# Weight rounding spread over five groups of an attention stage, and VectorE's own order for the first round of the feed-forward stage behind it

## The chip, the core and the metric

The kernel runs on one core of a Trainium2 chip. Five engines work side by side, each through its own queue in program order: TensorE (PE: matmuls and transposes into PSUM banks), VectorE (DVE), ScalarE (ACT), GpSimd (POOL) and SyncE (SP, here the DMA issuer). They are kept in order by semaphores alone: an instruction that produces something adds to a counter, and the one that needs it waits for a value. The metric is device time in microseconds (us) of one execution; lower is better. A difference below about 1% of this kernel's time can't be told from no change.

## The reference

Two layers over `x` of shape (32, 128, 128) and a context of shape (32, 77, 96). Each layer is a cross-attention and a feed-forward network, each added to `x`. The change touches the first layer and the preparation of both layers' weights:

```
x = x + cross_attention_0(layernorm(x), ctx, mask)      # 2 heads; keys: 77 context + 128 own
x = x + ffn_0(layernorm(x))
x = x + cross_attention_1(layernorm(x), ctx)            # 1 head
x = x + ffn_1(layernorm(x))

ffn_0:  scale = 1 / clip(mean(|w|), 1e-5);  wq = clip(round(w * scale), -1, 1) / scale   # three weights
        xq = clip(round(x * 127 / max|x| per token)) ...
        y  = bitlinear(silu(bitlinear(x, w_gate)) * bitlinear(x, w_up), w_down)
ffn_1:  per block of 32 weights: s = max(max|w| / 7, 1e-12);  w = clip(round(w / s), -8, 7) * s
```

## The kernel before

`x` lies whole in SBUF as `X` (128 tokens in the partitions, 32 items of 128 channels). The work goes over 8 groups (NG = 8) of 4 items (GT = 4), and each engine has its own hand-written list of operations. There is no scheduler: the order in the source is the order on the engine.

**First attention.** A software pipeline: `step(n, s)` does group n's scores, softmax and weighted values (`cur`), group n+1's normalisation, keys, queries and values (`front`), and the rest of group n-1 (`prev`). On VectorE a step begins with `normalise(n + 1)` (L1596: four tensor_scalar from `X` to `xh`), a small maximum (L1614), the copy of the last transposed probabilities (L1644) and `context_affine(n + 1)` (L1606, which makes `c0`, the operand of the context keys). TensorE transposes `xh` (L528) and multiplies the context keys (L536, needs `c0`). Late in a step TensorE runs `context_values` (L587). ScalarE computes the inverse deviation of groups 2 to 7 once, at the end of step 0 (L1098, L1101), and VectorE waits for it (`rstd_ready`) before `normalise(2)`.

GpSimd adds the output bias to a group of `X` (`add_output_bias(n)`, L350, a tensor_tensor) as soon as `normalise(n)` has read that group. Beside this it prepares the weights of both feed-forward stages, in place. Layer 0's three ternary weights: scaled and rounded (L377), floored (L380), capped (L383). Layer 1's three blockwise weights: divided (L366), rounded (L370), scaled back (L373). All 18 instructions stand in one piece, between the biases of groups 1 and 2. What they need comes from VectorE, between its steps 0 and 1: the block maxima (L1741, three reductions), their scale and inverse (L1744, L1745), and the ternary scales (L1747 to L1751).

**Between the stages.** The last attention group (7) is drawn together with the first feed-forward group (0). The ternary weights are transposed by TensorE there, the blockwise ones in rounds 3 to 5 of the feed-forward stage.

**First feed-forward stage.** GpSimd normalises group m (`f0_normalised`, L414, L417) and makes its integers (`f0_x_integers`, L425, L428), in one buffer `xh`, so that group m+1 starts when the integers of m are done. VectorE finds the maximum of each token (`f0_x_max`, L1770), its scale and inverse (L1776, L1781; the integers wait for the inverse) and the token scales (L1786). Then for each of the four items j of group n: TensorE `gate_up` (L735, L736), ScalarE `gate_silu` (L1263), VectorE `f0_hidden` (the product, L1795) and `f0_hidden_max` (L1799); for each pair of items scale, inverse and output scale (L1807, L1813, L1817), ScalarE `hidden_quantised` (L1271), TensorE's transposes (L753), ScalarE `hidden_T` (L1280), TensorE `down` (L764), VectorE `f0_residual` (L1824). `f0_step(n)` is one round of this, with the token maximum, scale and inverse of group n+2 in it. In round 0 it also holds the residual of attention group 7 (L1664), which TensorE waited for, by `x_added`, before any `gate_up` of items 2 and 3.

## Time and profile before

| | us |
|---|---|
| median of 3 runs | 462.43 (459.49 to 462.55) |
| the profiled execution, as timed | 463.4 |
| its span in the trace | 461.6 |
| TensorE matmul busy | 329.8 (71%) |
| VectorE busy | 362.4 (79%) |
| ScalarE busy | 306.1 (66%) |
| GpSimd busy | 118.1 (26%) |
| VectorE and issue in the chain that ended last | 25% and 13% |

No engine is busy all the time, so the shares alone bound nothing: the stages have different limits. By the trace the first attention with its eight groups lies at about 27 to 175 us, the first feed-forward stage at about 175 to 270, the second attention to about 320, and the second feed-forward stage behind it. Times of rows are us from the span's start. The granted TensorE clock is given as a share of 2.4 GHz: 1.00 is 2.4 GHz and 0.50 is 1.2 GHz.

### The profile page before, as it was taken

How to read it: one execution, taken by the hardware profiler on the slowest of the kernel's cores; microseconds unless marked ns; L12 is line 12 of the kernel's file. 1: busy time of each engine (PE TensorE's matmuls, PEld its weight loads, DVE VectorE, ACT ScalarE, POOL GpSimd, SP SyncE). 2: the span in 40 equal slices, each digit the busy share in tenths (PEclk: the TensorE clock that was granted, in tenths of full speed). 3: DMA queues.
4: the chain of work that ended last, by engine and by line, in shares of the span. 5: the costliest groups of instructions: out<-in, count | busy, mean ns of one | idle time of the engine just before them, and what ended most of it. 6: DMA issues, size and time to landing. Idle time of an engine off the chain costs nothing.

```text
span 461.6 us, 6417 instructions
## 1 busy us (share of the span) xinstructions
PE 329.8 (71%) x1995; PEld 242.1 (52%) x1995; DVE 362.4 (79%) x917; ACT 306.1 (66%) x536; POOL 118.1 (26%) x147
## 2 busy tenths in 40 slices
PE   0578899999999978566677689986999520000696
PEld 0446778878878967244344367774444100000396
DVE  5868858777877854888987766997587899999964
ACT  1476465675685664588877786798888994694170
POOL 2031298011011333333448349900000001000000
PEclk9999979999999995767765779999999975555799
DMA  6540000000000000000000000000000000000033
GB/s 159 142 135 2 0 1 1 1 1 1 1 1 0 4 0 1 0 2 0 2 1 1 0 2 0 2 2 0 0 1 1 0 0 0 0 1 0 0 92 91
DMA packets 16183, 7.51 MB, mean 16 GB/s; under 512 B 4948, under 2 KB 16022, under 8 KB 16151
## 3 DMA queue, kind: packets, MB, share of 16 engines
q1 hardware_dynamic: 15111, 6.59, 5.5%
q10 hardware_dynamic: 1040, 0.52, 0.4%
q8 instruction: 16, 0.26, 0.2%
q14 instruction: 16, 0.13, 0.1%
HBM read 5.02 MB, written 2.10 MB: 15 GB/s over the span
## 4 chain that ended last, share of the span: by engine, by line
PE 46%; DVE 25%; issue 13%; ACT 12%; POOL 1%; DMA 1%; POOLq 0%; ACTq 0%; DVEq 0%
PE bank L1015 6%; PE bank L1041 5%; PE bank L603 3%; ACT arena L1271 3%; DVE bst L1675 2%; DVE umaxs L2067 2%; DVE arena L2084 2%; PE bank L544 2%; DVE xh L1596 2%; PE bank L635 2%; PE bank L634 2%; PE bank L764 2%; PE bank L890 2%; PE bank L587 2%; PE bank L559 2%
## 5 line engine op out<-in xcount | busy, mean ns | idle before, releaser
L1048 PE MATMUL bank<-wgT,wuT 128*128 128x512 bf16 x16 | 5.0, 482 | 57.2 <-DVE arena L2120 57.2
L1502 ACT ACTIVATE scratch<-arena,magic_cols,scales 128x1536 f32<-128x1536 f32 x14 | 23.0, 1663 | 23.8 <-DVE scales L2022 9.9
L479 POOL PARTITION_ALL_REDUCE amax<-pmax x5 | 3.3, 654 | 131.1 <-DVE pmax L2108 40.1
L1175 ACT ACTIVATE arena<-bank 128x256 f32<-128x256 f32 x32 | 12.3, 384 | 35.8 <-PE bank L620 35.8
L1048 PEld LDWEIGHTS bank<-wgT,wuT 128*128 128x128 bf16 x16 | 1.8, 117 | 60.7 <-issue 59.9
L1263 ACT ACTIVATE arena<-bank,arena 128x512 f32<-128x512 f32 x32 | 21.8, 684 | 15.7 <-PE bank L736 15.5
L753 PE MATMUL bank<-ident,arena 128*128 128x128 f16 x128 | 16.5, 272 | 20.5 <-ACT arena L1271 19.8
L1165 ACT ACTIVATE arena<-bank,arena 128x205 f32<-128x205 f32 x64 | 29.8, 522 | 0.4 <-DVE arena L1635 0.4
L1459 ACT ACTIVATE arena<-bank 128x512 f32<-128x512 f32 x48 | 26.7, 592 | 4.7 <-PE bank L1015 4.7
L603 PE MATMUL bank<-arena 128*128 128x205 f32 x128 | 28.4, 346 | 0.0
L350 POOL TENSOR_TENSOR X<-X,bo_all 128x512 f32<-128x512 f32 x8 | 10.2, 1279 | 71.0 <-DVE xh L1596 64.3
L635 PE MATMUL bank<-arena 77*128 77x65 f32 x128 | 26.2, 288 | 0.0
L1015 PE MATMUL bank<-XT,wu1T 128*128 128x512 f32 x48 | 21.8, 601 | 5.5 <-ACT arena L1459 5.5
L753 PEld LDWEIGHTS bank<-ident,arena 128*128 128x128 f16 x128 | 9.6, 117 | 30.2 <-ACT arena L1271 29.5
L1271 ACT ACTIVATE arena<-scratch,magic_cols,arena 128x512 f16<-128x512 f32 x32 | 24.2, 806 | 1.4 <-DVE arena L1813 1.4
L634 PE MATMUL bank<-arena 128*128 128x65 f32 x128 | 24.7, 277 | 0.0
L1614 DVE TENSOR_SCALAR arena<-bank 128x308 f32<-128x308 f32 (+2 forms) x24 | 10.6, 442 | 17.8 <-PE bank L553 16.3
L603 PEld LDWEIGHTS bank<-arena 128*128 128x128 f32 x128 | 21.3, 191 | 3.4 <-issue 3.3
L1041 PE MATMUL bank<-wd1T,scratch 128*128 128x128 f32 x192 | 22.4, 278 | 0.8 <-DVE scratch L2156 0.8
L1041 PEld LDWEIGHTS bank<-wd1T,scratch 128*128 128x128 f32 x192 | 21.8, 192 | 1.7 <-DVE scratch L2156 1.3
L1795 DVE TENSOR_TENSOR scratch<-arena,bank 128x512 f32<-128x512 f32 x32 | 21.4, 672 | 1.0 <-ACT arena L1263 1.0
L634 PEld LDWEIGHTS bank<-arena 128*128 128x128 f32 x128 | 21.2, 204 | 1.8 <-issue 1.4
(271 smaller groups left out, 1119.9 us busy)
## 6 DMA issues: line engine op xcount, KB each, us to landing
out_x<-X SPq DMA_DIRECT2D x8, 256.0 KB, 2.3
X<-in_x SPq DMA_DIRECT2D x3, 512.0 KB, 5.4
X<-in_x ACTq DMA_DIRECT2D x1, 512.0 KB, 5.5
arena<-in_ctx SPq DMA_DIRECT2D x2, 231.0 KB
arena<-in_ctx SPq DMA_DIRECT2D x1, 462.0 KB
XT<-in_L_ffn_w_gate SPq DMA_DIRECT2D x1, 256.0 KB, 5.3
XT<-in_L_ffn_w_up SPq DMA_DIRECT2D x1, 256.0 KB, 5.2
XT<-in_L_ffn_w_down SPq DMA_DIRECT2D x1, 256.0 KB, 5.3
```

Source lines behind the costliest of these rows:

```text
L603: mm(o[:, h, :], lhsT=qh[s][:, h, j * 128:(j + 1) * 128], rhs=keys[s][:, j, :], start=(h == 0), stop=False)
L634: mm(o, lhsT=PTL[j % 2][:, h, :], rhs=VL[s][:, j, h, :], start=True, stop=False)
L635: last = mm(o, lhsT=PTC[j % 2][:, h, :], rhs=VC[s][:, j, h, :], start=False, stop=True)
L753: last = tp(o[:, (p * F0C + c) * 128:(p * F0C + c + 1) * 128], hq[p][:, c * 128:(c + 1) * 128], ident16[:])
L1015: last = mm(PS[2 + F1C * s + c][:], lhsT=w[:, c * 128:(c + 1) * 128], rhs=XT[:, bass.ds(n * TOK, TOK)], start=True, stop=True)
L1041: last = mm(PS[s][:, j * 128:(j + 1) * 128], lhsT=quant[s][:, c, j * 128:(j + 1) * 128], rhs=wd1T[:, c, :], start=(c == 0), stop=(c == F1C ...
L1165: last = f(P[j % 2][:, h, :], sc[:, h, :], ACT.Exp, bias=nb[:, j, h:h + 1], scale=fq[s][:, j, h:h + 1])
L1263: f(silu[p], PS[p][:], ACT.Silu, scale=token_scales[n % 3][:, 0, j:j + 1]).then_inc(sig("f0_silu_ready"), 1)
L1271: f(hq[p], hid[j], ACT.Identity, bias=magic_cols[:, 0:1], scale=hinv[:, j:j + 1]).then_inc(sig("f0_hq_ready"), 1)
L1459: f(h[:, c, bass.ds(n * TOK, TOK)], PS[2 + F1C * s + c][:], ACT.Copy).then_inc(sig(copied), 1)
L1502: f(tmp[s], GATE[:, :, bass.ds(n * TOK, TOK)], ACT.Identity, bias=MC, scale=scale).then_inc(sig(name), 1)
L1795: v.tensor_tensor(hid[j], silu[p], PS[2 + p][:], ALU.mult).then_inc(sig("f0_h_ready"), 1)
```

## The change

Two things are moved, and nothing is added to the arithmetic.

1. GpSimd's 18 rounding instructions no longer stand in one piece. The ternary ones come first, three behind each of the biases of groups 2, 3 and 4 (the first three also wait for the ternary scales), then the blockwise ones behind the biases of groups 5 and 6. The code waits for the block inverses before the bias of group 5. VectorE makes the ternary scales between steps 1 and 2, the first block maximum between steps 2 and 3, and the other two with scale and inverse between steps 3 and 4.
2. VectorE has `f0_first_step` for round 0 of the feed-forward stage. TensorE and ScalarE do item 2 of group 0 before the second transpose of integers, and TensorE's waits for the third ternary weight and for group 7's residual move from in front of item 2 to the two `down` operations that need them.

```diff
--- before.py
+++ after.py
@@ -361,29 +361,53 @@
             terns = (wg_n, wu_n, wd_n)
+
+            def tern_rounded(i):
+                pool.tensor_scalar(terns[i], terns[i], winv[:, i:i + 1], MAGIC, ALU.mult, ALU.add
+                                   ).then_inc(sig("tern_step"), 1)
...
+            def tern_floored(i):
+                pool.wait_ge(sig("tern_step"), i + 1)
+                pool.tensor_scalar(terns[i], terns[i], MAGIC, -1.0, ALU.subtract, ALU.max).then_inc(sig("tern_step"), 1)
...
+            def tern_capped(i):
+                pool.wait_ge(sig("tern_step"), i + 4)
+                pool.tensor_scalar(tern[i], terns[i], 1.0, None, ALU.min).then_inc(sig("tern_ready"), 1)
...
+            def block_divided(i):
+                pool.tensor_tensor(blocks[i], blocks[i], binv[:, i, :].unsqueeze(2).to_broadcast([128, F1C * NBK, BLOCK]),
+                                   ALU.mult).then_inc(sig("block_step"), 1)
+            add_output_bias(2)
+            pool.wait_ge(sig("winv_ready"), 1)
+            for i in range(3):
+                tern_rounded(i)
+            add_output_bias(3)
+            for i in range(3):
+                tern_floored(i)
+            add_output_bias(4)
+            for i in range(3):
+                tern_capped(i)
             pool.wait_ge(sig("binv_ready"), 1)
-            for i, w in enumerate(blocks):
-                pool.tensor_tensor(w, w, binv[:, i, :].unsqueeze(2).to_broadcast([128, F1C * NBK, BLOCK]), ALU.mult
-                                   ).then_inc(sig("block_step"), 1)
...
-            pool.wait_ge(sig("winv_ready"), 1)
-            for i, w in enumerate(terns):
-                pool.tensor_scalar(w, w, winv[:, i:i + 1], MAGIC, ALU.mult, ALU.add).then_inc(sig("tern_step"), 1)
...
-            for n in range(2, NG):
-                add_output_bias(n)
+            add_output_bias(5)
+            for i in range(3):
+                block_divided(i)
+            add_output_bias(6)
+            for i in range(3):
+                block_rounded(i)
+            for i in range(3):
+                block_scaled(i)
+            add_output_bias(7)
...
                 pe.wait_ge(sig("f0_hqT_ready"), pair_count(n, r))
+                if tile_count(n, j) == 1:
+                    pe.wait_ge(sig("wT_copied"), 3)
+                if tile_count(n, j) == 2:
+                    pe.wait_ge(sig("x_added"), NG + 1)
                 if tile_count(n, j) > 2:
...
@@ -798,7 +826,8 @@
 
             def f0_step(n, s):
 
-                gate_up(n, s, 2)
+                if n >= 1:
+                    gate_up(n, s, 2)
...
@@ -855,9 +884,8 @@
             pe.wait_ge(sig("x_added"), NG)
             gate_up(0, 0, 1)
             output_projection(z)
+            gate_up(0, 0, 2)
             x_int_transposed(1)
-            pe.wait_ge(sig("x_added"), NG + 1)
-            pe.wait_ge(sig("wT_copied"), 3)
             for n in range(NG - 2):
                 f0_step(n, n % 2)
...
-                gate_silu(n, s, 2)
+                if n >= 1:
+                    gate_silu(n, s, 2)
                 gate_silu(n, s, 3)
...
             gate_silu(0, 0, 0)
             copy_ot(z)
             gate_silu(0, 0, 1)
+            gate_silu(0, 0, 2)
             integer_xT(1, 1)
@@ -1734,15 +1764,15 @@
             step(-1, 1, prev=False, cur=False)
             step(0, 0, prev=False)
 
-            dve.wait_ge(sig("wf1_loaded"), 16 * 3)
             blocks = [w.rearrange("p c (b k) -> p (c b) k", k=BLOCK) for w in (wg1_n, wu1_n)]
             blocks.append(wd1_n.rearrange("p (b k) -> p b k", k=BLOCK))
-            for i, w in enumerate(blocks):
-                nc.vector.tensor_reduce(bmax[:, i, :], w, AX.X, ALU.max, apply_absolute_value=True
+
+            def block_maxima(i):
+                nc.vector.tensor_reduce(bmax[:, i, :], blocks[i], AX.X, ALU.max, apply_absolute_value=True
                                         ).then_inc(sig("bmax_ready"), 1)
-            dve.wait_ge(sig("bmax_ready"), 3)
-            small(nc.vector.tensor_scalar(bmax, bmax, 1.0 / 7.0, 1e-12, ALU.mult, ALU.max))
-            nc.vector.reciprocal(binv, bmax).then_inc(sig("binv_ready"), 1)
+
+            dve.wait_ge(sig("rstd_ready"), 2)
+            step(1, 1)
             dve.wait_ge(sig("wsum_ready"), 1)
             small(nc.vector.tensor_scalar(wscale[:], wsum, 1.0 / (F0 * D), 1e-5, ALU.mult, ALU.max))
             small(nc.vector.reciprocal(winv, wscale[:]))
...
-            dve.wait_ge(sig("rstd_ready"), 2)
-            for n in range(1, NG - 1):
+            step(2, 0)
+            dve.wait_ge(sig("wf1_loaded"), 16 * 3)
+            block_maxima(0)
+            step(3, 1)
+            block_maxima(1)
+            block_maxima(2)
+            dve.wait_ge(sig("bmax_ready"), 3)
+            small(nc.vector.tensor_scalar(bmax, bmax, 1.0 / 7.0, 1e-12, ALU.mult, ALU.max))
+            nc.vector.reciprocal(binv, bmax).then_inc(sig("binv_ready"), 1)
+            for n in range(4, NG - 1):
                 step(n, n % 2)
...
+            def f0_first_step():
+
+                f0_hidden(0, 0)
+                f0_hidden_max(0, 0)
+                f0_hidden(0, 1)
+                residual(NG - 1)
+                f0_hidden_max(0, 1)
+                f0_hidden_scale(0, 0)
+                f0_hidden(0, 2)
+                f0_hidden_inverse(0, 0)
+                f0_hidden_max(0, 2)
+                f0_output_scale(0, 0)
+                f0_x_max(2)
+                f0_hidden(0, 3)
+                f0_x_scale(2)
+                f0_hidden_max(0, 3)
+                f0_x_inverse(2)
+                f0_hidden_scale(0, 1)
+                f0_token_scales(2)
+                f0_hidden_inverse(0, 1)
+                f0_residual(0, 0)
+                f0_output_scale(0, 1)
+                f0_residual(0, 1)
+                new_moments(NG - 1, 1)
+
...
                     f0_x_max(n + 2)
                 f0_hidden_max(n, 0)
                 f0_hidden(n, 1)
-                if n == 0:
-                    residual(NG - 1)
                 if front:
                     f0_x_scale(n + 2)
...
-                if n == 0:
-                    new_moments(NG - 1, 1)
-                else:
-                    new_moments(n - 1, 2)
+                new_moments(n - 1, 2)
...
             f0_token_scales(1)
-            for n in range(NG - 1):
+            f0_first_step()
+            for n in range(1, NG - 1):
                 f0_step(n)
```

GpSimd's order, from the bias of group 1 on. `XT` holds the weights here and `X` with `bo_all` is a bias. Before:

```order
L350 TENSOR_TENSOR X<-X,bo_all 128x512
L366 TENSOR_TENSOR XT<-XT,arena 128x384 x3
L370 TENSOR_SCALAR XT<-XT 128x384 x3
L373 TENSOR_TENSOR XT<-XT,arena 128x384 x3
L377 TENSOR_SCALAR XT<-XT,arena 128x512 x3
L380 TENSOR_SCALAR XT<-XT 128x512 x3
L383 TENSOR_SCALAR XT<-XT 128x512 x3
L350 TENSOR_TENSOR X<-X,bo_all 128x512 x6
```

and changed:

```order
L350 TENSOR_TENSOR X<-X,bo_all 128x512 x2
L366 TENSOR_SCALAR XT<-XT,arena 128x512 x3
L350 TENSOR_TENSOR X<-X,bo_all 128x512
L371 TENSOR_SCALAR XT<-XT 128x512 x3
L350 TENSOR_TENSOR X<-X,bo_all 128x512
L375 TENSOR_SCALAR XT<-XT 128x512 x3
L350 TENSOR_TENSOR X<-X,bo_all 128x512
L378 TENSOR_TENSOR XT<-XT,arena 128x384 x3
L350 TENSOR_TENSOR X<-X,bo_all 128x512
L383 TENSOR_SCALAR XT<-XT 128x384 x3
L388 TENSOR_TENSOR XT<-XT,arena 128x384 x3
L350 TENSOR_TENSOR X<-X,bo_all 128x512
```

The bias of group 2 is now in front of all rounding, and each later bias has at most six rounding instructions before it.

VectorE's order at the start of round 0 of the feed-forward stage, from the first product on. Before:

```order
L1795 TENSOR_TENSOR scratch<-arena,bank 128x512 [waits f0_silu_ready]
L1770 TENSOR_REDUCE arena<-xh 128x4 [waits f0_xh_ready]
L1799 TENSOR_REDUCE arena<-scratch 128x1 [waits f0_h_ready]
L1795 TENSOR_TENSOR scratch<-arena,bank 128x512 [waits f0_silu_ready]
L1664 TENSOR_TENSOR X<-X,bank 128x512 [waits xb_ready,y_ready]
L1776 TENSOR_SCALAR arena<-arena 128x8 [waits f0_scale_step]
L1799 TENSOR_REDUCE arena<-scratch 128x1 [waits f0_h_ready]
L1781 RECIPROCAL arena<-arena 128x4 [waits f0_scale_step]
```

and changed (L1833 is the product, L1837 its maximum, L1694 the residual of group 7, L1808 the token maximum of group 2):

```order
L1833 TENSOR_TENSOR scratch<-arena,bank 128x512 [waits f0_silu_ready]
L1837 TENSOR_REDUCE arena<-scratch 128x1 [waits f0_h_ready]
L1833 TENSOR_TENSOR scratch<-arena,bank 128x512 [waits f0_silu_ready]
L1694 TENSOR_TENSOR X<-X,bank 128x512 [waits xb_ready,y_ready]
L1837 TENSOR_REDUCE arena<-scratch 128x1 [waits f0_h_ready]
L1845 SCALAR_TENSOR_TENSOR arena<-arena 128x2 [waits f0_hmax_ready,f0_ag_ready]
L1833 TENSOR_TENSOR scratch<-arena,bank 128x512 [waits f0_silu_ready]
L1851 RECIPROCAL arena<-arena 128x2 [waits f0_hscale_step]
L1837 TENSOR_REDUCE arena<-scratch 128x1 [waits f0_h_ready]
L1855 TENSOR_TENSOR arena<-arena 128x2
L1808 TENSOR_REDUCE arena<-xh 128x4 [waits f0_xh_ready]
```

The token maximum of group 2, second in line before, now stands behind three products and their maxima, behind the residual, and behind the inverse that releases ScalarE's quantising of items 0 and 1.

## Rows read from the trace of the kernel before

**Rows 1.** Busy time by engine (PE, PEld, DVE, ACT, POOL), granted clock, DMA; two stretches.
```profile
54.95:75.20 20.25, 18.40 (x107) 15.03 (x107) 14.21 (x43) 10.46 (x24) 20.25 (x18) 0.83 0.00 1
...
93.00:109.76 16.76, 16.69 (x121) 14.36 (x119) 13.12 (x44) 11.23 (x27) 1.27 (x1) 1.00 0.01 1
```

**Rows 2.** Chain that ended last: start, length, what it was; steps 1 to 3.
```profile
58.66 1.03 PE bank L536 x2
...
70.51 0.89 PE bank L587 x8
...
78.92 0.79 PE bank L536 x2
...
88.30 0.89 PE bank L587 x8
...
95.67 0.79 PE bank L536 x2
```

**Rows 3.** VectorE in order of time (start, length, then engine), steps 0 to 1.
```profile
52.33 1.46 DVE L1741 TENSOR_REDUCE arena<-XT 128x12 f32<-128x384 f32 x3
...
54.34 0.10 DVE L1747 TENSOR_SCALAR wscale<-arena 128x3 f32<-128x3 f32 x1
...
54.95 2.54 DVE L1596 TENSOR_SCALAR xh<-X,moments,rstd 128x128 f32<-128x128 f32 x4
...
57.81 0.42 DVE L1606 TENSOR_SCALAR arena<-cT,v_L_xattn_ln_x_g,v_L_xattn_ln_x_b 96x308 f32<-96x308 f32 x1
```

**Rows 4.** ScalarE in order of time, end of step 0.
```profile
54.69 0.22 ACT L1101 ACTIVATE rstd<-rln 128x24 f32<-128x24 f32 x1
```

**Rows 5.** TensorE in order of time (in brackets: idle before, releaser), steps 1 and 3.
```profile
57.54 1.11 PE L528 MATMUL bank<-ident,xh 128*128 128x128 f32 x4 [1.85 <-DVE xh L1596]
...
95.00 0.60 PE L528 MATMUL bank<-ident,xh 128*128 128x128 f32 x4
```

**Rows 6.** GpSimd in order of time, steps 1 to 3.
```profile
54.50 2.41 POOL L366 TENSOR_TENSOR XT<-XT,arena 128x384 f32<-128x384 f32 x3 [10.46 <-DVE arena L1745]
56.89 4.64 POOL L370 TENSOR_SCALAR XT<-XT 128x384 f32<-128x384 f32 x3
...
63.90 2.03 POOL L377 TENSOR_SCALAR XT<-XT,arena 128x512 f32<-128x512 f32 x3
...
75.95 1.30 POOL L350 TENSOR_TENSOR X<-X,bo_all 128x512 f32<-128x512 f32 x1
...
94.17 1.27 POOL L350 TENSOR_TENSOR X<-X,bo_all 128x512 f32<-128x512 f32 x1 [15.48 <-DVE xh L1596]
```

**Rows 7.** VectorE in order of time, starts of steps 2 and 3.
```profile
75.21 2.13 DVE L1596 TENSOR_SCALAR xh<-X,moments,rstd 128x128 f32<-128x128 f32 x4
...
93.00 1.08 DVE L1596 TENSOR_SCALAR xh<-X,moments,rstd 128x128 f32<-128x128 f32 x4
...
94.41 1.21 DVE L1606 TENSOR_SCALAR arena<-cT,v_L_xattn_ln_x_g,v_L_xattn_ln_x_b 96x308 f32<-96x308 f32 x1
```

**Rows 8.** VectorE in order of time, round 0 of the feed-forward stage.
```profile
179.97 0.68 DVE L1795 TENSOR_TENSOR scratch<-arena,bank 128x512 f32<-128x512 f32 x1
184.42 0.69 DVE L1770 TENSOR_REDUCE arena<-xh 128x4 f32<-128x512 f32 x1 [3.77 <-POOL xh L417]
...
195.44 0.65 DVE L1795 TENSOR_TENSOR scratch<-arena,bank 128x512 f32<-128x512 f32 x1
...
206.46 0.65 DVE L1795 TENSOR_TENSOR scratch<-arena,bank 128x512 f32<-128x512 f32 x1
```

**Rows 9.** GpSimd in order of time, the same round.
```profile
187.79 1.04 POOL L425 TENSOR_TENSOR xh<-xh,arena 128x512 f32<-128x512 f32 x1 [3.40 <-DVE arena L1781]
```

**Rows 10.** TensorE in order of time, the same round.
```profile
180.70 2.07 PE L651 MATMUL bank<-woT,arena 128*128 128x128 f32 x8
```

**Rows 11.** ScalarE in order of time, the same round.
```profile
188.02 0.69 ACT L1263 ACTIVATE arena<-bank,arena 128x512 f32<-128x512 f32 x1 [4.10 <-PE bank L736]
...
191.67 1.11 ACT L1280 ACTIVATE arena<-bank,magic_cols 128x1024 bf16<-128x1024 f16 x1 [0.70 <-PE bank L753]
```

More of the change, by code:

```diff
@@ L381, in _ @@
-            for i, w in enumerate(terns):
-                pool.wait_ge(sig("tern_step"), i + 4)
-                pool.tensor_scalar(tern[i], w, 1.0, None, ALU.min).then_inc(sig("tern_ready"), 1)
-            for n in range(2, NG):
-                add_output_bias(n)
+            def tern_rounded(i):
[4 more added lines that the diff above has]
+                pool.tensor_scalar(terns[i], terns[i], MAGIC, -1.0, ALU.subtract, ALU.max).then_inc(sig("tern_step"), 1)
@@ new lines, in tern_capped, with block_rounded @@
+            def tern_capped(i):
[4 more added lines that the diff above has]
+                                   ALU.mult).then_inc(sig("block_step"), 1)
+            def block_rounded(i):
+                pool.wait_ge(sig("block_step"), i + 1)
+                pool.tensor_scalar(blocks[i], blocks[i], MAGIC, MAGIC, ALU.add, ALU.subtract
+                                   ).then_inc(sig("block_step"), 1)
@@ new lines, in block_scaled @@
+            def block_scaled(i):
+                pool.wait_ge(sig("block_step"), i + 4)
+                pool.tensor_tensor(blocks[i], blocks[i], bmax[:, i, :].unsqueeze(2).to_broadcast([128, F1C * NBK, BLOCK]),
+                                   ALU.mult).then_inc(sig("block_ready"), 1)
+            add_output_bias(2)
[5 more added lines that the diff above has]
+                tern_floored(i)
```

16 lines of the change are left out of this document (2 added, 14 removed).

## The prediction

> **What bounds the kernel now.** I read the table of busy time by stretches first, then the chain that ended last, then each engine's list in order of time around the two places that the change touches. "Step" is a step of the first attention, "round" one of the feed-forward stage.
>
> In a regular attention step TensorE is the bound. In the 16.76 us of step 3 its matmuls are busy for 16.69, VectorE for 13.12, ScalarE for 11.23 [rows 1]. So work moved on VectorE or GpSimd costs nothing there until it makes TensorE wait, and the list shows how far it is from that: `xh` is complete at 93.00 + 1.08 = 94.08, while TensorE comes to its transpose (L528) at 95.00, so `xh` has 0.9 us to spare. The operand of the context keys (L1606) is complete at 94.41 + 1.21 = 95.62 and its matmul (L536) starts at 95.67, so that one has nothing [rows 2, 5, 7].
>
> Steps 1 and 2 are not regular. From L536 to L587 step 1 takes 70.51 - 58.66 = 11.85 us, step 2 88.30 - 78.92 = 9.38. From L587 to the next L536 it is 78.92 - 70.51 = 8.41 and then 95.67 - 88.30 = 7.37 [rows 2]. The stretch with the slow step has a granted clock of 0.83, against 1.00 later [rows 1]: about 0.34 x 20.25 = 6.9 us of it at 1.2 GHz. Before it the engine had sat idle for 1.85 us, waiting for `xh` [rows 5].
>
> In round 0 of the feed-forward stage VectorE waits 3.77 us, in front of its second instruction, for GpSimd's group 2, and the round takes 195.44 - 179.97 = 15.47 us, the next one 206.46 - 195.44 = 11.02 [rows 8].
>
> **The change, part by part.**
>
> *VectorE's weight statistics out of the gap between steps 0 and 1.* They fill 52.33 to 54.95: 2.01 us for the block maxima and inverse, 0.61 for the ternary scales [rows 3]. But `normalise(2)` also waits for ScalarE's inverse deviations, which end at 54.69 + 0.22 = 54.91 [rows 4], so taking them out gains nothing: the normalisation still starts at about 54.95, after an idle VectorE.
>
> *GpSimd's burst out of that place.* Three tensor_tensor of GpSimd run from 54.50 to 56.91 beside that normalisation, which takes 2.54 us where 1.08 is normal [rows 3, 6, 7]. Without them `xh` is complete at 56.03 instead of 57.49. TensorE ran dry at 57.54 - 1.85 = 55.69, so its gap shrinks from 1.85 to 0.34. The bias of group 2 now comes right behind the normalisation as in later steps, and there L536 follows the end of `xh` by 95.67 - 94.08 = 1.59. L536 thus starts at 57.6 instead of 58.66: **gain 1.0**.
>
> *The clock.* With a gap of 0.34 and then one of 1.1 in front of L536 I expect the clock to stay at 2.4 GHz, as it does in step 2, where the gap in front of L536 is there too. Then L536 to L587 takes 9.38 and not 11.85: **gain 2.47**. The unknown has two ends in rows: 2.47, or 0 if it falls all the same. I take 2.47, because step 2 is the nearest row to what step 1 becomes.
>
> *Start of step 2.* Before, the bias of group 2 was late and ran at 75.95 into the normalisation (2.13 us instead of 1.08) [rows 6, 7], one cause of the 8.41 against 7.37. Now the ternary scales (0.61) stand there and the first three roundings (L377, 2.03 us [rows 6]) run beside the normalisation. `xh` has 0.9 us to spare, so 0.61 is hidden. The bias of group 3 comes only behind these roundings, when L1606 is already done. That one takes 0.42 with no tensor_tensor of GpSimd beside it (at 57.81, under L370) and 1.21 with one (at 94.41, under L350) [rows 3, 6, 7]. So +0.61 and -0.79 leave L1606 in time, and the 8.41 becomes 7.37: **gain 1.04**.
>
> The weighing here is whether GpSimd's tensor_scalar also holds VectorE up. L1606 ran in its normal 0.42 beside L370, so I take 0. The other end is that it does as L366 did, and adds up to one third of it for each rounding: 2.54 - 1.08 = 1.46 over three, of which 0.3 is hidden, so up to 1.2 lost. The Trainium skill speaks for that end: "SBUF — State Buffer", section "SBUF: two separate sides", says that VectorE and GpSimd hold a shared port pair for a whole instruction and the other is blocked, with no exception for GpSimd's tensor_scalar. The row at 57.81 disagrees with it. By the rule the sum would be some 1.2 us smaller.
>
> *Start of step 3.* One block maximum, 1.46 / 3 = 0.49. The bias of group 4 follows `xh` as it does now, so the whole chain shifts: `xh` still has time, L1606 has none. **Loss 0.45.** The floors (L380) run behind the bias, under VectorE work that reads PSUM.
>
> *Start of step 4.* Two maxima, scale and inverse: 2.01 - 0.49 = 1.52, on a chain with no time to spare. **Loss 1.5**, as a gap of 0.6 in front of L528 and one of 0.9 in front of L536.
>
> *Steps 4 to 6.* The divisions (2.41) follow the bias of group 5 and the rest that of group 6. GpSimd idles 15.48 us between two biases [rows 6], and no series is longer than 4.64 + 2.4 = 7.1, so no bias becomes late. Beside the divisions VectorE has only small instructions, which TensorE needs more than a microsecond later: 0. No weight is late: the last is ready at some 135, the first use is in round 3, behind 206.
>
> Attention: 1.0 + 2.5 + 1.0 - 0.45 - 1.5 = **2.6**.
>
> *Round 0.* With the new order nothing but ScalarE's silu and the residual holds VectorE. The output projection ends at 180.70 + 2.07 = 182.77 [rows 10], and gate/up of item 2 stands directly behind it instead of behind the residual. Its silu can start at about 183.6 instead of 188.02 [rows 11]. From there to `hidden_T` (L1280) it was 191.67 - 188.02 = 3.65; one copy of integers (0.69, as the silu) now stands between: 183.6 + 3.65 + 0.69 = 187.9, so 3.75 earlier. That is the path to the first residuals and the end of the round: 195.44 - 3.75 = 191.7.
>
> What is late next is GpSimd. Group 2's token maximum is taken at some 185.8 instead of 184.42, behind four more VectorE instructions, but then without the old pieces between. From the silu's end at 184.3 I count five long instructions at about 0.6 (the spacing of 512-element ones here), one of 0.68 and small ones, 3.6 us: the inverse is there at 187.9, against 187.79 before [rows 9]. GpSimd then needs four passes of 1.04 with small gaps, 4.4 us, to bring group 3 at 192.3. VectorE wants it behind the first product of round 1, 191.7 + 0.6 = 192.3. So it just fits. **Gain 3.7**, of which I take 3.6. Ends: 0 if GpSimd or the half clock eats it; 15.47 - 11.02 = 4.45 at most, a regular round [rows 8].
>
> Both terms are on one chain to the end, through stages that the change leaves alone. Sum: 2.6 + 3.6 = 6.2 us. The profiled execution took 463.4, so it becomes 457.2. The median of 462.43 is 1.0 below that, so I forecast **456.2** for the median.
>
> **The rivals.**
>
> *A. The clock falls once more in the attention* (chance 0.17), in step 1 all the same or at the new gaps of step 4, 0.6 and 0.9 us. For it: 1.85 us was enough before step 1. Against: each new gap is shorter. Price 2.47: gain 3.7, time 458.7.
>
> *B. Round 0 gives little* (0.13). The wait for group 2 moves to group 3, or TensorE at 1.2 GHz (its 2.07 us projection is at that clock) holds the silu. Against: the count above, which leaves no wait. Gain 2.6 to 3.5, time about 459.5.
>
> *C. GpSimd's tensor_scalar blocks VectorE* (0.08), by the rows of L366: 1.2 less, gain 5.0, time 457.4.
>
> *D. Slower* (0.05). The gaps of step 4 pull the clock down, and it doesn't come back for steps 4 to 6, where TensorE is the bound. In step 1, 6.9 us at 1.2 GHz cost 2.47, so a whole step of 16.76 costs 6.0. Two such steps turn the gain of 6.2 into a loss of 5.8: 468.2. It decides from one step on. Against it: in step 1 the clock came back within that step.
>
> *E. Only the order changes* (0.05): a wait that I don't see keeps both places as they are, 462.4.
>
> **How the numbers follow.** The forecast has 0.52, A 0.17, B 0.13, C 0.08, D 0.05, E 0.05. A difference of 1% is 4.6 us, about what a measurement of this kernel tells from no change. Faster by over 1% is below 457.8. That is most of the forecast (0.48 of 0.52, given that the three runs shown differ by 3 us among themselves), of C (0.06) and a piece of A (0.05), together 0.59. Slower by over 1% is D, 0.05. The rest is 0.36. The range reaches from the forecast with a full round gained and the clock kept (456.2 - 0.9, and 1.5 for the spread of runs), 453.8, to A and B with it, 460.6. It leaves out D, E and edges of B, under 0.2.
>
> **What would show it.** Right: in step 1 the clock stays at 1.00 and L536 to L587 takes about 9.4; `normalise(2)` takes 1.1 us but starts no earlier relative to ScalarE's deviations; the 8.4 is 7.4; L536 of step 4 comes some 2.6 earlier than its old time; round 0 takes 11.8 instead of 15.5, with no wait over 0.5 for GpSimd. Wrong: a second stretch of half clock between steps 1 and 6, L1606 longer than 0.5 in step 2, or a wait of some microseconds for GpSimd in round 1.

## The result, and the profile after

The changed kernel takes 458.75 us in the median (457.45 to 460.09, 20 runs), the kernel before 463.32 (459.3 to 465.91, 20 runs): ratio 0.9931 [0.9906, 0.9955]. By the ratio that is a gain of 3.2 us and by the medians one of 4.6, where I had forecast 6.2: a small gain, under 1%. The time of 458.75 lies in the range given and on the place of rival A (458.7), but by another cause, as will be seen. The profiled execution took 460.06, nearly the longest of the 20, with a span of 458.1 (before 463.4 and 461.6). Here and below the medians are over all runs, while the ratios leave out runs over 1.5% above the fastest of the same kernel, which matters for the feed-forward part alone (3 and 4 of its 6 runs are left out).

The table of busy time by stretches, for steps 1 and 2 of the changed kernel and the ways between them, answers to [rows 1, 2]. Columns: busy time of PE, PEld, DVE, ACT and POOL, then granted clock.

```profile
57.46:66.68 9.22, 9.22 (x56) 7.28 (x57) 6.86 (x19) 7.61 (x18) 0.00 (x0) 1.00 0.01 2
66.68:76.08 9.40, 7.68 (x64) 7.06 (x63) 8.04 (x29) 3.10 (x11) 3.55 (x5) 1.00 0.00 1
76.08:88.66 12.58, 12.58 (x56) 9.25 (x57) 6.92 (x19) 8.40 (x18) 5.54 (x3) 0.73 0.00 1
88.66:96.65 7.99, 7.47 (x65) 7.08 (x64) 6.66 (x25) 3.01 (x10) 1.50 (x2) 1.00 0.00 0
```

The chain of the changed kernel, for [rows 2]; L560 are the context's keys, L611 its values:

```profile
57.46 0.79 PE bank L560 x2
...
66.85 0.89 PE bank L611 x8
...
76.08 0.79 PE bank L560 x2
...
88.82 0.89 PE bank L611 x8
...
96.65 0.79 PE bank L560 x2
...
106.03 0.89 PE bank L611 x8
...
114.08 0.79 PE bank L560 x2
```

and of the kernel before, behind its [rows 2]:

```profile
105.06 0.89 PE bank L587 x8
...
112.42 0.79 PE bank L536 x2
```

The chain gives the values 0.16 to 0.17 us later than TensorE's own list does, and the keys of step 1 before 0.21 later, so two times are compared only within one view. By the chain, step 1 starts at 57.46 (forecast 57.6) and stays at full clock: 66.85 - 57.46 = 9.39 us to the context's values, where the kernel before had 11.85. Then comes what I had not forecast: 9.23 us to step 2 instead of 7.37 (before 8.41), and a step 2 of 12.74 us (9.38 before), at a mean clock of 0.73. In this execution the half clock only changed its place.

VectorE in order of time, starts of steps 1, 2 and 4 of the changed kernel, for [rows 3, 7]; L1626 is the normalisation, L1636 the context keys' operand:

```profile
54.77 1.12 DVE L1626 TENSOR_SCALAR xh<-X,moments,rstd 128x128 f32<-128x128 f32 x4 [2.53 <-ACT rstd L1129]
72.18 2.33 DVE L1626 TENSOR_SCALAR xh<-X,moments,rstd 128x128 f32<-128x128 f32 x4
74.82 1.21 DVE L1636 TENSOR_SCALAR arena<-cT,v_L_xattn_ln_x_g,v_L_xattn_ln_x_b 96x308 f32<-96x308 f32 x1
...
113.60 0.43 DVE L1636 TENSOR_SCALAR arena<-cT,v_L_xattn_ln_x_g,v_L_xattn_ln_x_b 96x308 f32<-96x308 f32 x1
```

GpSimd in the same kernel, for [rows 6]; L366 is now the scaled rounding (a multiplication by a column and an addition), L371 the floor:

```profile
55.96 1.27 POOL L350 TENSOR_TENSOR X<-X,bo_all 128x512 f32<-128x512 f32 x1 [12.00 <-DVE xh L1626]
72.37 2.06 POOL L366 TENSOR_SCALAR XT<-XT,arena 128x512 f32<-128x512 f32 x3 [15.14 <-DVE scale_consts L1781]
74.59 1.26 POOL L350 TENSOR_TENSOR X<-X,bo_all 128x512 f32<-128x512 f32 x1 [0.16 <-DVE xh L1626]
75.83 5.79 POOL L371 TENSOR_SCALAR XT<-XT 128x512 f32<-128x512 f32 x3
...
113.42 1.73 POOL L350 TENSOR_TENSOR X<-X,bo_all 128x512 f32<-128x512 f32 x1 [12.56 <-DVE xh L1626]
```

In step 1 the normalisation is short again and starts when ScalarE's deviations are there, 0.18 earlier than before: the 2.6 us of statistics had indeed cost nothing there. In front of step 2 it takes 2.33 us, beside three scaled roundings from 72.37 to 74.43. The bias of group 3 waits for `xh` and so begins at 74.59, just ahead of L1636 at 74.82, which takes 1.21, its long time. In step 4 it is the other way round: L1636 at 113.60 takes 0.43, and the bias beside it (from 113.42) takes 1.73 instead of 1.27. There GpSimd paid.

TensorE of the changed kernel, for [rows 5]: the transposes of `xh` (L552) and the context's keys (L560) at both starts.

```profile
55.94 0.65 PE L552 MATMUL bank<-ident,xh 128*128 128x128 f32 x4 [0.43 <-DVE xh L1626]
57.46 0.79 PE L560 MATMUL bank<-arena,wkvT 96*128 96x308 f32 x2 [0.87 <-DVE arena L1636]
...
74.56 0.66 PE L552 MATMUL bank<-ident,xh 128*128 128x128 f32 x4 [0.85 <-DVE xh L1626]
76.08 0.79 PE L560 MATMUL bank<-arena,wkvT 96*128 96x308 f32 x2 [0.87 <-DVE arena L1636]
```

Behind the second pair of gaps, from 77.2 to 84.0, the granted clock is 0.52 in the mean and 0.50 (1.2 GHz) up to 83.2.

VectorE in rounds 0 and 1 of the feed-forward stage, for [rows 8]; L1833 is the product, L1808 the token maximum, L1862 the residual (of L1833 only the first of each round):

```profile
179.70 0.68 DVE L1833 TENSOR_TENSOR scratch<-arena,bank 128x512 f32<-128x512 f32 x1
...
184.46 0.68 DVE L1808 TENSOR_REDUCE arena<-xh 128x4 f32<-128x512 f32 x1
...
190.23 0.65 DVE L1833 TENSOR_TENSOR scratch<-arena,bank 128x512 f32<-128x512 f32 x1
191.12 0.69 DVE L1808 TENSOR_REDUCE arena<-xh 128x4 f32<-128x512 f32 x1 [0.23 <-POOL xh L441]
...
196.23 0.35 DVE L1862 SCALAR_TENSOR_TENSOR X<-bank,arena,X 128x128 f32<-128x128 f32 x1 [2.25 <-PE bank L792]
...
202.70 0.65 DVE L1833 TENSOR_TENSOR scratch<-arena,bank 128x512 f32<-128x512 f32 x1
```

The wait of 3.77 us for GpSimd is gone. Round 0 takes 190.23 - 179.70 = 10.53 us (before 15.47), round 1 12.47 (before 11.02), both 23.00 against 26.49.

The path through it, for [rows 10, 11]: the output projection, ScalarE's silu of item 2 and its `hidden_T`.

```profile
179.97 1.16 PE L675 MATMUL bank<-woT,arena 128*128 128x128 f32 x8 [0.26 <-ACT arena L1209]
...
181.59 0.69 ACT L1291 ACTIVATE arena<-bank,arena 128x512 f32<-128x512 f32 x1 [1.10 <-PE bank L760]
...
185.87 1.12 ACT L1308 ACTIVATE arena<-bank,magic_cols 128x1024 bf16<-128x1024 f16 x1 [0.49 <-PE bank L777]
```

The projection ran at full clock (1.16 us, before 2.07), so the silu starts at 181.59, 2.0 ahead of the forecast 183.6.

Where the 3.5 us of span come from, by the first matmul of step 6 (147.59, before 145.93), the first product (179.70, before 179.97) and the first of round 2 (202.70, before 206.46): steps 0 to 6 lose 1.66, the last attention group gives 1.93, rounds 0 and 1 give 3.49, all behind them takes 0.26. The 1.93 is no part of the change: before, the clock was at half from 173.5 to 183.7, and now it wasn't. About 1.0 of the 3.49 has the same source, as experiment 2 shows.

### The profile page after: what moved, and what is told of

It reads as the page before. It is cut to its first block, busy times and chain, and to the rows that moved or that the text cites. A ratio compares the mean times of both kernels' runs of the same rounds, so it can differ in the third digit from the quotient of the medians.

```text
span 458.1 us, 6410 instructions
## 1 busy us (share of the span) xinstructions
PE 324.7 (71%) x1986; PEld 236.7 (52%) x1995; DVE 361.3 (79%) x917; ACT 305.9 (67%) x536; POOL 118.6 (26%) x147
## 4 chain that ended last, share of the span: by engine, by line
PE 46%; DVE 31%; ACT 13%; issue 7%; POOL 1%; DMA 1%; ACTq 0%; DVEq 0%; POOLq 0%
PE bank L1043 6%; PE bank L1069 5%; PE bank L627 3%; DVE scratch L1833 2%; DVE umaxs L2124 2%; DVE arena L2177 2%; DVE arena L2141 2%; DVE bst L1705 2%; PE bank L568 2%; PE bank L659 2%; DVE omaxs L2124 2%; DVE xh L1626 2%; PE bank L658 2%; ACT arena L1299 2%; PE bank L583 2%
## 5 line engine op out<-in xcount | busy, mean ns | idle before, releaser
L1076 PE MATMUL bank<-wgT,wuT 128*128 128x512 bf16 x15 | 5.9, 578 | 57.6 <-DVE arena L2177 57.6
L659 PE MATMUL bank<-arena 77*128 77x65 f32 x128 | 25.2, 279 | 0.0
L658 PE MATMUL bank<-arena 128*128 128x65 f32 x128 | 23.6, 266 | 0.3 <-DVE arena L1684 0.2
L627 PEld LDWEIGHTS bank<-arena 128*128 128x128 f32 x128 | 21.6, 192 | 4.0 <-issue 3.9
L1833 DVE TENSOR_TENSOR scratch<-arena,bank 128x512 f32<-128x512 f32 x32 | 21.4, 672 | 1.2 <-ACT arena L1291 1.2
L1043 PE MATMUL bank<-XT,wg1T 128*128 128x512 f32 x48 | 22.1, 623 | 0.0
L1837 DVE TENSOR_REDUCE arena<-scratch 128x1 f32<-128x512 f32 x32 | 21.8, 682 | 0.4
```

The lines of the kernel that those rows point to most:

```text
L627: mm(o[:, h, :], lhsT=qh[s][:, h, j * 128:(j + 1) * 128], rhs=keys[s][:, j, :], start=(h == 0), stop=False)
L658: mm(o, lhsT=PTL[j % 2][:, h, :], rhs=VL[s][:, j, h, :], start=True, stop=False)
L659: last = mm(o, lhsT=PTC[j % 2][:, h, :], rhs=VC[s][:, j, h, :], start=False, stop=True)
L1043: last = mm(PS[2 + F1C * s + c][:], lhsT=w[:, c * 128:(c + 1) * 128], rhs=XT[:, bass.ds(n * TOK, TOK)], start=True, stop=True)
L1833: v.tensor_tensor(hid[j], silu[p], PS[2 + p][:], ALU.mult).then_inc(sig("f0_h_ready"), 1)
```

## The experiments

Two questions: what makes the start of step 2 slow, and whether the half clock follows from it; and what the new round 0 gives. For the first I held that the scaled roundings block VectorE; the rivals were the order of the bias, and the statistics' place. For the clock I held that the pair of gaps brings the fall, against chance from one execution to the next. "K to V" is the way from the context's keys to its values within a step, by TensorE's own list, 9.22 at full clock, and "V to K" the way on to the next step, 7.53 in a regular step of the kernel before and 8.58 in front of its step 2; the changed kernel has 9.40 there. All ratios are against the kernel before, run on the same chip.

**1. The attention part alone** (VectorE's order in round 0 as before).

> The attention part of the change alone; round 0 of the feed-forward stage has the order of before. Theory 1 (GpSimd's three roundings with the scale from a column hold VectorE's normalisation of group 3 up, and the gap that this makes lowers TensorE's clock in step 2): normalisation of group 3 takes 2.3 us, L536's counterpart of step 4 comes 1.7 us later than before, granted clock 0.5 for about 7 us in step 2, and the time is 0 to 2 us above before, so the part gains nothing. Theory 2 (the part gains the 2.6 us that were forecast and the loss of the profiled run lies in its own clock pattern): 2 to 3 us below before.

463.24 us, ratio 1.0031 [0.9999, 1.0062]: on its own this part gains nothing. The normalisation in front of step 2 takes 2.32 again, V to K 9.40, and the clock falls again, for 3.4 us, half of what was expected: K to V 10.91.

**2. The feed-forward part alone**, in two series.

> The feed-forward part alone; weights' statistics and rounding as before. Theory 1 (round 0 gives 3.5 us whatever the attention does): 3 to 4 us below before, ratio about 0.992, the whole measured gain of the change. Theory 2 (part of the gain in the changed kernel came from the attention): 1 to 2 us below before.

> The feed-forward part alone once more, since its first six runs lay 9 us apart: theory 3 to 4 us below the kernel before, ratio 0.992; 4 to 9 if its gain is really larger than that of the whole change.

458.53 us, ratio 0.9834 [0.9761, 0.9907], and 460.31, ratio 0.9849 [0.9744, 0.9954]. The intervals are wide, since its runs go from 452.88 to 461.97; by the medians the gains are 4.7 and 3.3 us, as large as that of the whole change. So this part alone gives the measured gain. Both profiled executions (461.97 and 461.12) are among its longest, and no trace is kept of one near 453.

In both, rounds 0 and 1 take 11.5 + 12.5 = 24.0 us against 26.5, where the changed kernel had 10.5 + 12.5. Over the 13 traces here with the new order and no idle matmuls in the rounds, round 0 takes 11.5 in the five that had 6.8 to 10.2 us of half clock in the last attention group, and 10.5 in the eight that had 0 to 3.4. The kernel before had 10.2 there. At a like clock the new order thus gives 15.47 - 11.5 = 4.0 in round 0 and 2.5 over both rounds; the remaining 1.0 of the changed kernel's 3.49 goes with the clock ahead of the rounds. Round 1 took 12.44 to 12.47 in all 13. In the old order it took 11.02 in the kernel before, but 12.13 in kernels 1 and 14, so of the 1.45 that it lengthened by, only 0.3 is sure to be the order's.

**3. The scaled roundings moved behind the bias of group 3**, nothing else.

```diff
             add_output_bias(2)
+            add_output_bias(3)
             pool.wait_ge(sig("winv_ready"), 1)
             for i in range(3):
                 tern_rounded(i)
-            add_output_bias(3)
```

> The change with one move: the three scaled roundings of GpSimd stand behind the bias of group 3 and not in front of it, so that nothing of GpSimd runs beside the normalisation of group 3. Theory 1: that normalisation takes 1.1 us instead of 2.3, the clock stays at 1.00 through step 2, and the kernel is 3 to 4 us faster than the changed one, 6 to 8 below before. Theory 2 (the 0.6 us of ternary scales on VectorE alone lower the clock): the normalisation is short but step 2 still has about 7 us of half clock, and the gain over the changed kernel is about 1 us.

457.24 us (455.6 to 458.47), ratio 0.9905 [0.9866, 0.9944]. VectorE in front of step 2:

```profile
73.56 1.11 DVE L1626 TENSOR_SCALAR xh<-X,moments,rstd 128x128 f32<-128x128 f32 x4
74.99 1.20 DVE L1636 TENSOR_SCALAR arena<-cT,v_L_xattn_ln_x_g,v_L_xattn_ln_x_b 96x308 f32<-96x308 f32 x1
```

The normalisation is back at 1.11, V to K is 76.25 - 68.07 = 8.18 instead of 9.40. So the roundings cost 1.22 there, and the 0.61 of ternary scales are left (8.18 against 7.53). No half clock follows (K to V 9.22). The time is 1.5 us below the changed kernel's, and not the 3 to 4 expected. That speaks against a full fall of the clock in most runs of the changed kernel, unless kernel 3 lost as much elsewhere.

**4. VectorE's statistics back in the gap between steps 0 and 1**, with the roundings spread and the new round 0.

```diff
+            dve.wait_ge(sig("bmax_ready"), 3)
+            small(nc.vector.tensor_scalar(bmax, bmax, 1.0 / 7.0, 1e-12, ALU.mult, ALU.max))
+            nc.vector.reciprocal(binv, bmax).then_inc(sig("binv_ready"), 1)
             dve.wait_ge(sig("wsum_ready"), 1)
...
+            dve.wait_ge(sig("rstd_ready"), 2)
+            for n in range(1, NG - 1):
                 step(n, n % 2)
```

> The change with VectorE's weight statistics back in the gap between steps 0 and 1, where VectorE waits for ScalarE's deviations anyway; GpSimd's rounding stays spread, and the scaled roundings now run in the middle of step 1. Theory 1: no step from 1 to 6 is longer than 16.8 us between its context-key matmuls, clock 1.00 in all of them, and the time is 7.5 to 9 us below before, 4 to 5 below the changed kernel. Rival (the statistics cost the same wherever they stand): no faster than the kernel with the roundings behind the bias.

454.46 us, ratio 0.9868 [0.9803, 0.9933]. V to K in front of steps 2, 3 and 4 is 7.53, 7.53 and 7.30, where the changed kernel has 9.40, 7.99 and 8.21: the statistics in the steps, with what they bring, cost 1.87 + 0.46 + 0.91 = 3.2 us. In the gap they had cost nothing: V to K in front of step 1 is 8.36 with them there and 8.37 without.

**5. As 4, but the old burst in one piece**, only behind the bias of group 2; the cut is against the kernel before, which also gets the new round 0.

```diff
             terns = (wg_n, wu_n, wd_n)
+
+            add_output_bias(2)
             pool.wait_ge(sig("binv_ready"), 1)
...
-            for n in range(2, NG):
+            for n in range(3, NG):
                 add_output_bias(n)
```

> The kernel before with the new round 0 and one more move: the bias of group 2 stands in front of GpSimd's rounding, which stays in one piece behind it; VectorE's statistics where they were. Theory (what had to go was GpSimd beside the normalisation of group 2, and spreading was not needed): step 1 is regular and at full clock, the piece ends at about 79, the bias of group 3 comes late but beside nothing that TensorE waits for soon, and the time is within 1 us of the kernel with the rounding spread and the statistics early. Rival (a piece of 21 us hurts wherever it stands): 2 to 4 us slower than that kernel.

454.33 us, ratio 0.9819 [0.9764, 0.9875], the same as 4. Its step 6 starts at 142.44 (4: 142.54). To give the rounding out over groups was not needed: with one bias in front of it the time is the same.

**6 and 7. Other forms beside the normalisation of group 3**, from kernel 4: the three scaled roundings held back until they ran beside it, and, in 7, the three floors (subtract a constant, maximum with a constant), there with the bias of group 3 behind them. The cut is that of 6.

```diff
             pool.wait_ge(sig("winv_ready"), 1)
+            pool.wait_ge(sig("moments_ready"), NG + 1)
             for i in range(3):
                 tern_rounded(i)
```

> The kernel with the statistics in the early gap, and GpSimd's three scaled roundings (tensor_scalar, multiply by a column and add) held until the end of step 1, so that they run beside the normalisation of group 3, with nothing added on VectorE. Theory 1 (this form blocks VectorE): the normalisation takes about 2.3 us instead of 1.1, step 2 falls to half clock for about 7 us, and step 2 is 3 to 4 us longer than 16.8. Rival (it was the ternary scales on VectorE that made the gap): normalisation 1.1 us, no fall.

> The same, but with the three floors (tensor_scalar with two immediates: subtract, max) beside the normalisation of group 3; the scaled roundings run in the middle of step 1. If only the first form blocks, as the row of L1606 beside L370 said of two immediates: normalisation 1.1 to 1.3 us, step 2 at 16.8 us and clock 1.00. If every instruction of GpSimd that reads SBUF blocks: normalisation up to 1.1 + 3 x 1.9 us, capped by what runs beside it, over 2.3 us, and a fall of the clock.

456.32 us, ratio 0.9857 [0.9791, 0.9923], and 454.67, ratio 0.9828 [0.9767, 0.989]. The normalisation beside the scaled roundings, on VectorE:

```profile
71.84 1.80 DVE L1627 TENSOR_SCALAR xh<-X,moments,rstd 128x128 f32<-128x128 f32 x4
73.97 0.44 DVE L1637 TENSOR_SCALAR arena<-cT,v_L_xattn_ln_x_g,v_L_xattn_ln_x_b 96x308 f32<-96x308 f32 x1
```

and beside the floors, on VectorE:

```profile
73.04 1.40 DVE L1627 TENSOR_SCALAR xh<-X,moments,rstd 128x128 f32<-128x128 f32 x4
74.76 0.59 DVE L1637 TENSOR_SCALAR arena<-cT,v_L_xattn_ln_x_g,v_L_xattn_ln_x_b 96x308 f32<-96x308 f32 x1
```

Scaled roundings add 0.7, floors 0.3, where 1.08 is normal. The overlaps differ: in 6 the roundings ran for 1.5 us of the normalisation (from 72.11), in the changed kernel for 2.06, which added 1.25; in 7 the floors ran for 1.2 us of it (from 73.21; the rest of their 5.8 us came later), and in 5 for all of it, which took 1.47. Per us of overlap the scaled roundings thus add 0.5 to 0.6 and the floors 0.3; the tensor_tensor of [rows 6] added 0.75 (1.46 over 1.96 us). The two forms differ in operand, in operation and in length (0.69 us each against 1.93), and no run parts these. In 6 nothing of it reached TensorE's chain (V to K 7.48, no half clock), because `xh` was ready early and L1637 took its short time: here came what I had counted on, from a normalisation that did not also start late. The expected fall of the clock missed, but TensorE had no gap here that could have brought it.

**8 and 9. The delay without the roundings**: idle reductions in front of `normalise(3)`, two and then three, in kernel 4.

```diff
-            for n in range(1, NG - 1):
+            step(1, 1)
+            for i in range(3):
+                nc.vector.tensor_reduce(idle_out[:, i, :], X[:, B - GT:B, :], AX.X, ALU.max)
+            for n in range(2, NG - 1):
                 step(n, n % 2)
```

> The kernel with the statistics in the early gap, plus two reductions of 512 elements on VectorE (about 1.2 us) in front of the normalisation of group 3, whose result nothing uses; GpSimd does nothing there. It makes the delay of the changed kernel without its contention. Theory 1 (the delay alone lowers the clock): TensorE waits about 0.3 us before L552 and about 0.9 before L560, and if that gap is enough, step 2 has about 7 us at half clock and takes about 20 us. Rival (the clock fell from the longer pair of gaps in the changed kernel, 0.8 and 0.9 us or more): step 2 takes 18 us at most, clock 1.00.

> As the kernel with the delay of 1.2 us, but three idle reductions, 1.85 us, in front of the normalisation of group 3: the 0.6 us of ternary scales and the 1.25 us of blocking of the changed kernel together, without any contention. Theory (the length of the two gaps decides, whatever made them): TensorE waits about 0.85 and 0.87 us as in the changed kernel, the clock falls to 0.5 for about 7 us in step 2, and step 2 takes about 20.5 us instead of 16.8. Rival (GpSimd's contention itself, or chance, lowered it): step 2 takes 18.5 to 19 us, its own delay only, clock 1.00.

455.04 us, ratio 0.9837 [0.977, 0.9905], and 454.89, ratio 0.9865 [0.9786, 0.9943]. With two of them V to K is 8.71, with three 9.30, nearly as in the changed kernel. TensorE's gaps in 9:

```profile
75.87 0.66 PE L553 MATMUL bank<-ident,xh 128*128 128x128 f32 x4 [0.76 <-DVE xh L1627]
77.39 0.79 PE L561 MATMUL bank<-arena,wkvT 96*128 96x308 f32 x2 [0.86 <-DVE arena L1637]
```

Nearly the same gaps, and the clock stayed at 1.00 (K to V 9.22). Here the theory of the gaps missed.

**10 to 12. Is it chance?** The changed kernel again; kernel 9 again; and the changed kernel with four idle matmuls in front of the transposes of group 3.

```diff
-                pe.wait_ge(sig("xh_ready"), m + 1)
...
+                if m == 3:
+                    for i in range(4):
+                        mm(bA[0][:], lhsT=first_row[:], rhs=penalty[:, 0:512], start=True, stop=True)
+                pe.wait_ge(sig("xh_ready"), m + 1)
```

> The changed kernel once more, for its clock in step 2. If the fall belongs to it: half clock from about 77, L560 of step 2 to L611 12.6 us, or about 11 where only half of the stretch is hit. If it was chance: 9.2 us and a time near 456.

> The kernel with 1.85 us of idle reductions once more. If gaps of 0.76 and 0.86 us leave the clock alone: 9.2 us from L561 to L612 again. If it depends on where they fall in time: a fall in about half of such executions, 11 to 12.6 us.

> The changed kernel, with four bf16 matmuls of 512 columns, whose result nothing uses, in front of the transposes of group 3, so that TensorE works through most of the 0.85 us in which it waits for the late normalisation of step 2. VectorE and GpSimd are as in the changed kernel. Theory (the gap takes the clock): no fall in step 2, from L560 to L611 9.2 us instead of 12.6, the normalisation still 2.3 us, and 3 us below the changed kernel where that one falls. Rival (the fall has another cause, or comes by chance): step 2 falls as before and the time is that of the changed kernel, 458 to 460.

The changed kernel, run once more, took 459.18. TensorE of that execution:

```profile
75.75 0.66 PE L552 MATMUL bank<-ident,xh 128*128 128x128 f32 x4 [0.86 <-DVE xh L1626]
77.28 0.79 PE L560 MATMUL bank<-arena,wkvT 96*128 96x308 f32 x2 [0.87 <-DVE arena L1636]
```

and its table by stretches behind these gaps:

```profile
67.87:77.28 9.41, 7.68 (x65) 7.07 (x64) 8.05 (x29) 3.11 (x11) 3.56 (x5) 1.00 0.00 1
77.28:86.50 9.22, 9.22 (x56) 7.28 (x57) 6.86 (x19) 8.02 (x18) 5.53 (x3) 1.00 0.01 2
```

The same code with the same two gaps and the same 9.41 before step 2, but no half clock. It had one in step 0 instead (3.4 us from about 39) and one of 10.2 us in the last attention group. Kernel 9 again (457.97) had none in step 2 either. With the idle matmuls (457.31, ratio 0.9895 [0.9841, 0.9949]) there was none, but after the second execution of the changed kernel that says nothing. So these gaps don't decide it. With the gap of 1.85 us in front of step 1, by contrast, a fall of 6.8 us followed in all three traces at hand (the kernel before and both of the feed-forward part alone), and in the 14 traces without that gap step 1 had a fall twice only, of 3.4 us (kernels 13 and 14). All three are long executions, though (463.4, 461.97, 461.12), of kernels that also run in 457.9 and 452.9; whether the fall follows in those is not shown. What made the clock fall behind the short gaps in two executions, and not in the others, stays open.

**13 and 14. Idle matmuls in the feed-forward rounds.** To kernel 4 three idle bfloat16 matmuls of 512 columns are added in front of each pair of hidden transposes in rounds 0 to 6, where TensorE would wait for ScalarE; then the same with the old order of round 0.

```diff
-                pe.wait_ge(sig("f0_hq_ready"), tile_count(n, 2 * r + p))
...
+                if p == 0 and n < NG - 1:
+                    pe.wait_ge(sig("wT_copied"), 3)
+                    for i in range(3):
+                        mm(PS[4][:], lhsT=wuT[:, 0:128], rhs=wgT[:], start=True, stop=True)
+                pe.wait_ge(sig("f0_hq_ready"), tile_count(n, 2 * r + p))
```

> The kernel with the statistics in the early gap, plus three matmuls of 512 columns, whose result nothing uses, in front of each pair of hidden transposes in rounds 0 to 6 (42 in all), in gaps in which TensorE waits for ScalarE. Theory (round 1 took 12.45 us instead of 11.0 because of the half clock, so what round 0 gains comes back there): the stretch of 20.5 us at half clock is gone or shorter, round 1 takes about 11.0 us, and the time is 1 to 3 us below the kernel without them. Rival (round 1 is longer because ScalarE and VectorE are in another order behind the new round 0): round 1 stays at 12.4 us, and the matmuls that run over a gap make the kernel 0 to 3 us slower.

> The kernel with the additional matmuls in the feed-forward rounds, but with the order of before in round 0 (statistics early, rounding spread, as there). It tells what the new order of round 0 is worth when the clock stays up. Theory (round 0 gains 4.9 us and round 1 gives 1.4 back only by its half clock): 4.5 to 5 us slower than with the new order, rounds 0 and 1 together 26.5 against 21.5. Rival (what round 0 gains returns in round 1 by the order of ScalarE and VectorE): 3 to 3.5 us slower.

447.58 us (447.08 to 451.6), ratio 0.9721 [0.9654, 0.9787], the shortest time of all kernels here, and 6.9 us below kernel 4, where 1 to 3 were expected. Rounds 0 and 1 and the five behind them in it:

```profile
175.58:197.45 21.87, 13.48 (x108) 7.57 (x109) 18.60 (x61) 16.89 (x28) 12.48 (x12) 1.00 0.00 1
197.45:247.81 50.36, 33.89 (x258) 18.10 (x263) 46.87 (x149) 41.61 (x62) 28.80 (x36) 0.97 0.00 1
```

and the like stretches in kernel 4:

```profile
176.16:199.13 22.97, 15.57 (x94) 9.11 (x93) 19.02 (x61) 15.71 (x27) 12.47 (x12) 0.71 0.00 1
```

At a clock of 1.00 both rounds take 21.87 instead of 22.97, and the five rounds behind them 50.36 instead of 253.78 - 199.13 = 54.65 (the first products of rounds 2 and 7 in kernel 4). So most of the gain is in rounds 2 to 6. The forecast of a round 1 of 11.0 missed: it takes 12.30 at full clock too. VectorE at its start:

```profile
187.00 0.69 DVE L1804 TENSOR_REDUCE arena<-xh 128x4 f32<-128x512 f32 x1 [1.19 <-POOL xh L441]
```

GpSimd is late by 1.19 us with group 3, where the changed kernel waited 0.23: round 0 was 0.96 shorter (9.57 for 10.53), and GpSimd's group 3 did not come sooner with it. The changed kernel in turn, at half clock, waited 2.25 us for TensorE in front of the residual, this one 0.82. Most of what the clock gives back in round 1, GpSimd takes.

With the old order of round 0 the time is 454.09, ratio 0.9793 [0.9735, 0.9852], 6.5 us more (4.5 to 5 were expected), and 6.8 by the spans of the two traces. Its rounds 0 and 1:

```profile
177.18:192.12 14.94, 8.78 (x48) 3.87 (x46) 10.08 (x30) 7.64 (x11) 8.31 (x8) 0.74 0.01 1
192.12:204.25 12.13, 9.84 (x62) 6.22 (x63) 9.78 (x32) 9.51 (x18) 4.16 (x4) 0.72 0.00 1
```

27.07 us against 21.87: with the idle matmuls the new order is worth 5.2 there. The other 1.6 lies ahead of the rounds, in the last attention group, where this execution had 10.2 us of half clock and the other 3.4. How much of the 5.2 is the old order itself and how much the clock (0.73 against 1.00) these two runs don't part.

## Why the prediction was wrong where it was

*The statistics out of the gap, and the burst away from step 1*: right. Start of step 1 at 57.46 for 57.6, gain 1.20 for 1.0; the clock stayed up there, 11.85 - 9.39 = 2.46 for 2.47.

*Start of step 2*: this step failed, with a forecast gain of 1.04 and a measured loss of 9.23 - 8.41 = 0.82. The failed term is the 0 for GpSimd's tensor_scalar. It took [rows 6]' L370 (two constants, 1.55 us each) as the price for L377 (a multiplication by a column), which by kernels 3 and 6 stretches the normalisation from 1.1 to 1.8 and 2.3. That is rival C, which I had given 0.08 and a price of up to 1.2. Kernel 3 measured 1.22, but the agreement is in part luck: 0.3 of my price was to be hidden, and nothing was. For a second thing went with it. With a normalisation that late the bias of group 3 ends its waiting together with it and stands beside L1636 all the same, so the 0.79 that I took off for a short L1606 did not come, and the 0.61 of ternary scales that it was to cover lay open. 1.25 + 0.61 is the 1.86 by which 9.23 exceeds the 7.37 forecast. In this the rule of the Trainium skill ("SBUF — State Buffer", section "SBUF: two separate sides"), which I had set aside, was the better guide: the scaled form does hold VectorE up. As a rule for every instruction the floors speak against it: each takes 1.93 us, and 1.2 us of them beside the normalisation added 0.3.

*Starts of steps 3 and 4*: loss 7.83 - 7.37 = 0.46 for 0.45, right, and 8.05 - 7.36 = 0.69 for 1.5, too dear. The price of 1.5 left out that L1636 could come out short: in step 4 it took 0.43 beside the bias, which took 1.73 in its place. That the short time of L1606 needs the absence of a tensor_tensor, as I had read from two rows, is thus not so; what decides which of the two waits is not shown. In sum step by step: 1.20 + 2.46 - 0.82 - 0.46 - 0.69 = 1.69 for a forecast of 2.6.

*The clock*: rival A's event came, at a place I had not named, in the profiled execution: 12.74 - 9.38 = 3.36 us. That turns 1.69 into the -1.66 seen at step 6. But as another execution of the same kernel shows, it is not a price of the change. Three executions with these roundings and these gaps had the fall twice (the changed kernel, the attention part alone) and once not; that the median of the attention part alone shows no gain (ratio 1.0031) would fit with a fall in most of its runs, while the mere 1.5 us of experiment 3 speak against it. How frequent it is, and whether the change makes it more so, is not settled.

*Round 0*: 3.49 for 3.6, which is right in sum by luck. The path was read rightly: from the silu of item 2 to `hidden_T` it took 185.87 - 181.59 = 4.28, for 4.34. But round 0 gained 4.94, more than the 4.45 that I had called the most, about 1.0 of it by the clock ahead of it, and 1.45 went back in round 1, which I had left at 11.0. At the clock of the kernel before, the two rounds gain 2.5, and so 1.1 less than forecast. "It just fits" for GpSimd was right at the half clock (0.23 of waiting) and off by 1.2 us at full clock.

## What to carry to other kernels

Before moving work beside another engine's instruction, find a row with the very form of instruction that will stand there: for the same overlap a scaled rounding (column, multiply and add) held VectorE up about twice as long as a floor (constants, subtract and maximum). Work that lay in a gap that another engine kept open cost nothing here; moving it out gained nothing and lost 3.2 us where it arrived. And where an engine's clock sinks in a stage with many short waits, idle matmuls in those waits can be worth more than the reorderings tried (454.46 to 447.58 here), while one trace cannot tell where the clock will fall: run the same kernel twice before explaining it.

## What was not expected of the hardware

- GpSimd's scaled tensor_scalar on 128x512 takes 0.69 us and its constant one 1.93; 2.06 us of the fast one stretch VectorE's normalisation from 1.08 to 2.33, the slow one beside all of it only to 1.47 (kernel 5).
- VectorE and GpSimd can each be the one that waits: a 96x308 tensor_scalar beside a bias took 1.21 with the bias at 1.26 in step 2, and 0.43 with the bias at 1.73 in step 4.
- Stretches of half clock come at different places in executions of the same kernel, with the same gaps of about 0.86 us in front. In step 1 of kernel 13 a fall followed gaps of 0.42 and 0.87, the same as in the changed kernel, which had none there.
- 42 idle matmuls raised the mean granted clock of the span from 0.871 to 0.922, and the kernel that has them is 6.9 us shorter.
